# Adding DMAs put both expert choices of a token onto the shared expert's result, rows carry their expert weight, and the top-k tie count is joined to the mask

## The chip, the cores and the metric

One core of a Trainium2 chip runs the whole kernel. The metric is the device time of one execution in microseconds (us). The profile's span runs from the first to the last instruction of one profiled execution, and stands 1.7 us below that execution's own time.

## The reference

Two layers over x of shape (2, 1024, 256), all float32. The first is attention with a bias for each head, then a second, small attention, added to x. The second layer, which this case is about, is a mixture of experts followed by a routed feed-forward block:

```
scores = softmax((h @ wt.T + g @ wg.T) / 2)              # 8 experts, 2048 tokens
topk_w, topk_idx = top_k(scores, 2); topk_w /= topk_w.sum(-1) + 1e-20
y_all[e] = (leaky(h @ w_gate[e]) * (h @ w_up[e])) @ w_down[e]
y = sum_k topk_w[k] * y_all[topk_idx[k]]                 # two experts for each token
y = y + (leaky(h @ sw_gate) * (h @ sw_up)) @ sw_down     # shared expert
s = y @ w_router                                         # one score for each token
top_idx = top_k(s, 768 of the 1024 of its batch)         # earlier token first on a tie
out = h + where(chosen, gelu(y @ w_block), y)
```

Here h is the sum from the first layer, called X1 in the kernel.

## The kernel before

Everything is one program with an instruction stream for each engine and semaphores between them. The tokens are 16 tiles of 128 rows (NT = 16), 8 for each of the two batches (TB = 8); four tiles are a quarter (TT = 4, NC_ = 4). The last part of the program, which the change touches, goes through these stages:

1. **Routing.** TensorE turns X1 and computes the expert logits. VectorE takes the softmax and the two best experts of each token (top_s holds their two scores), and from counts that TensorE makes it works out a slot for each choice in a list sorted by expert (SI). The slots are cut into NBK = 39 blocks of 128 rows, each for one expert. EBI names the expert of each block. At its end, behind EXPERT_IDS, VectorE works out the two normalised weights of each token into W2 (R1 is the reciprocal of their sum).
2. **Scatter to XS.** XS is a table in DRAM of 39 x 128 rows of 257 numbers: 256 of the token and its home, the row number in YS to which its result goes. It is filled with padding early on (PZ, whose home is out of bounds). AI holds the same 257 numbers for each token in SBUF. POOL writes the homes of the first choices with an iota and issues 16 indirect DMAs (line 2369), then does the same in two halves for the second choices (line 2378); a memset of a scratch tile stands between two of them. Meanwhile TensorE, VectorE and ScalarE compute the shared expert, and its result is Y.
3. **Block loop.** SyncE loads block b from XS into XB, which is a ring of 6. TensorE turns it, multiplies it by the gate and up weights of its expert, turns the product and multiplies it by w_down. VectorE copies the homes into IB (line 2724) and computes the leaky product in three instructions. ScalarE copies out of PSUM three times a block, last the result into YB (line 2612). POOL scatters YB to YS by IB (line 2386). YS has a row for each token and choice.
4. **Combine.** SyncE waits until all scatters have landed and then loads YS back a quarter at a time into YR, which has two buffers (line 2327, 1 MB each, both choices). VectorE computes Y = YR * W2 + Y for each tile and choice: 32 instructions (line 2748). As each tile's Y is whole, POOL writes Z = X1 + Y (line 2392; Z lies in WGU).
5. **Scores.** For each quarter TensorE turns Y (result_turned, line 2534), multiplies by the router weights (line 2542) and turns the scores again (own_scores, line 2549); ScalarE copies FT and SR. Then through_block multiplies the quarters by w_block (line 2557), ScalarE applies gelu into GE, and POOL takes Y off GE (line 2395).
6. **Choice of 768 of 1024.** For each batch b, compare(b) on VectorE has one instruction for each tile q that compares the tile's own scores with all scores from tile q on (GT, bfloat16, with the count of larger ones in cnt, line 2761), and one for the ties inside the tile: equal and earlier, by the mask low (eqj, line 2764). masks_counted on TensorE sums the columns of GT for the tiles before q (line 2573). choose(b) puts the counts together into sel, and finish(b) computes Z = GE * sel + Z (line 2782); SyncE writes each quarter of Z out (line 2331). VectorE's order is compare(0), compare(1), choose(0), finish(0), choose(1), finish(1). TensorE counts the masks of batch 0 after the first quarter of through_block and those of batch 1 after the last.

Of the kernel before, what the change touches and what calls it, by code (L numbers as in the profile page):

```python
# [5 lines left out]
F32 = mybir.dt.float32  # L6
BF16 = mybir.dt.bfloat16
U8 = mybir.dt.uint8
ALU = mybir.AluOpType
# [3 lines left out]
P = 128  # L13
# [20 lines left out]
RING = 6  # L34
# [51 lines left out]
def program(nc, x, bias1, cond, mask, g_in, null_bias, wq1, wkv1, wo1, g_out, wq2T, bq2, wk2T, bk2, wv2T,  # L86
            bv2, gamma, wtT, wgT, w_gate, w_up, w_down, sw_gate, sw_up, sw_down, w_router, w_block, out):
    top = ExitStack()
    with top:
# [23 lines left out]
        AI = tensor(top, "AI", [P, NT, D + 1])  # L113
# [54 lines left out]
        XS = nc.dram_tensor("XS", (NBK * SLOTS, D + 1), F32, kind="Internal").ap()  # L168
# [3 lines left out]

        def pad_row(pool, PZ):

            pool.memset(PZ[:, 0:D], 0.0)
            pool.memset(PZ[:, D:D + 1].bitcast(I32), PAD).then_inc(s_pz, 1)

        def pad_slots(sp, PZ):

            sp.wait_ge(s_pz, 1)  # L180
            sp.dma_start(XS.rearrange("(a p) d -> p a d", p=P),
                         PZ[:, :].unsqueeze(1).broadcast_to([P, NBK * SUB, D + 1])).then_inc(s_pre, 16)
# [370 lines left out]
        def mix_few():  # L553
# [8 lines left out]
            with ExitStack() as st:  # L562
# [35 lines left out]
                PZ = tensor(st, "PZ", [P, D + 1])  # L598
# [1506 lines left out]
        with nc.If(early != 0):  # L2105
# [12 lines left out]
            with ExitStack() as st:  # L2118
                PZ = tensor(st, "PZ", [P, D + 1])
# [32 lines left out]
        with ExitStack() as s3:  # L2152
            W2 = tensor(s3, "W2", [P, 2, NT])
# [5 lines left out]
            with ExitStack() as st:  # L2159
# [41 lines left out]
                XB = [tensor(st, f"XB{i}", [P, SUB, D + 1]) for i in range(RING)]  # L2201
                YB = [tensor(st, f"YB{i}", [P, SUB, D]) for i in range(RING)]
                IB = tensor(st, "IB", [P, NBK, SUB], I32)
                XT = [tensor(st, f"XT{i}", [P, KD, SLOTS]) for i in range(2)]
                HT = [tensor(st, f"HT{i}", [P, SLOTS]) for i in range(2)]
                YR = [tensor(st, f"YR{i}", [P, TT, 2, D]) for i in range(2)]
# [7 lines left out]
                eqj = tensor(st, "eqj", [P, 4, P])  # L2214
                cnt = tensor(st, "cnt", [P, NT, 2])
                need = tensor(st, "need", [P, TB])
                rank = tensor(st, "rank", [P, NT])
# [38 lines left out]
                s_yr = [sem(st, f"s_yr{i}") for i in range(2)]  # L2256
                s_y = sem(st, "s_y")
# [45 lines left out]

                def used(i, b):

                    return 16 * SUB * (b // RING + 1)

                @blk.sync
                def _(sp):
# [11 lines left out]
                    for i in range(RING):  # L2321
                        sp.wait_ge(s_ys[i], 16 * SUB * len(range(i, NBK, RING)))
                    picks = YS.rearrange("(t p k) d -> p t k d", p=P, k=2)
                    for c in range(NC_):
                        if c >= 2:
                            sp.wait_ge(s_y, 2 * TT * (c - 1))
                        sp.dma_start(YR[c % 2][:, :, :, :], picks[:, TT * c:TT * c + TT, :, :]).then_inc(s_yr[c % 2], 16)
# [7 lines left out]
                def _(pool):  # L2335
# [35 lines left out]
                    for g in range(2):  # L2371
# [3 lines left out]
                        pool.wait_ge(s_i1, g + 2)  # L2375
# [22 lines left out]
                def _(pe):  # L2398
# [128 lines left out]
                    def result_turned(c):  # L2527
                        pe.wait_ge(s_y, 2 * TT * (c + 1))
# [39 lines left out]
                    def masks_counted(b):  # L2568
                        for q in range(1, TB):
                            t = b * TB + q  # L2570
                            pe.wait_ge(s_gt, t)
                            for a in range(q):
                                mm = pe.matmul(larger(t), GT[a][:, (q - a) * P:(q - a + 1) * P], one_b[:, :],
                                               start=a == 0, stop=a == q - 1)
# [9 lines left out]
                def _(act):  # L2584
# [9 lines left out]
                    for i in range(NBK + 3):  # L2594
# [13 lines left out]
                        if b >= 0:  # L2608
# [3 lines left out]
                            act.copy(YB[b % RING][:, :, :], result(b)[:, 0:SUB * D].rearrange("p (n d) -> p n d", d=D)).then_inc(yb_done, 1)  # L2612
# [13 lines left out]
                def _(dve):  # L2626
# [196 lines left out]
```

## Time and profile before

| what | us |
|---|---|
| runs, median (lowest to highest) | 388.48 (386.22 to 388.92) |
| the profiled execution's own time | 387.94 |
| its span | 386.2 |

| engine | busy us | share of the span |
|---|---|---|
| TensorE | 306.6 | 79% |
| VectorE | 207.0 | 54% |
| POOL (GpSimd) | 182.3 | 47% |
| ScalarE | 135.9 | 35% |

The shares are means over stages that differ. The block loop runs from 258 to 326 us of the span and the combine, the scores and the choice from 330 to the end. A matmul's busy time counts its wait in the engine's own pipeline; the granted clock is given as a share of TensorE's full clock.

### The profile page before, as it was taken

What the parts mean: (1) busy time and instruction counts of PE and PEld (TensorE: products, weight loads), DVE (VectorE), ACT (ScalarE), POOL (GpSimd) and SP (SyncE); (2) the same over time, 40 slices, a digit from 0 to 9 for tenths busy, and PEclk for the clock granted to TensorE, in tenths of its full rate; (3) what the DMA queues carried; (4) which work ended last, traced back from release to release, by engine and by line L of the source; (5) the groups of instructions that cost most, each with busy time, mean ns of one, the idle gap of its engine ahead of it and who ended that gap; (6) DMA issues with size and microseconds to landing.
All of it is one profiled execution on the core that took longest, in us unless ns stands there. A gap on an engine that the chain in (4) does not pass through costs nothing.

```text
span 386.2 us, 5777 instructions
## 1 busy us (share of the span) xinstructions
PE 306.6 (79%) x1625; PEld 209.6 (54%) x1625; DVE 207.0 (54%) x730; ACT 135.9 (35%) x428; POOL 182.3 (47%) x306
## 2 busy tenths in 40 slices
PE   0499999988998978977692999719999997068990
PEld 0246767655774735443531665418888885035680
DVE  0724555521742237796458344504555553199996
ACT  1146676753111166572210000003555554014440
POOL 1308998863020000167404878732666666166380
PEclk9999999999999685798896799968999999558996
DMA  4779950000019800000100222243555441642006
GB/s 129 218 188 276 309 151 3 2 0 1 2 48 299 186 0 0 3 0 0 29 1 35 88 98 82 92 125 98 161 158 165 146 126 43 207 133 98 0 2 218
DMA packets 36186, 37.84 MB, mean 98 GB/s; under 512 B 5423, under 2 KB 31792, under 8 KB 36147
## 3 DMA queue, kind: packets, MB, share of 16 engines
q1 hardware_dynamic: 31762, 28.90, 26.5%
q0 software_dynamic: 3408, 8.41, 6.2%
q8 instruction: 17, 0.28, 0.3%
q10 hardware_dynamic: 976, 0.08, 0.2%
q14 instruction: 23, 0.18, 0.2%
HBM read 21.74 MB, written 16.55 MB: 99 GB/s over the span
## 4 chain that ended last, share of the span: by engine, by line
PE 22%; POOL 11%; DVE 9%; DMA 5%; issue 4%; ACT 1%; DVEq 0%; POOLq 0%; SPq 0%
PE psU L2489 9%; POOL XS L2369 4%; PE psY L2507 4%; POOL XS L2378 4%; DVE Y L2748 3%; DMA YR<-YS 3%; PE psG L2479 2%; POOL pause L2358 2%; DVE WGU L2782 2%; DVE GT L2761 2%; PE psY L2499 1%; PE psU L2557 1%; PE psG L2413 1%; PE psU L2413 1%; DVE eqj L2764 1%
## 5 line engine op out<-in xcount | busy, mean ns | idle before, releaser
L2386 POOL DMA_INDIRECT YS<-YB,IB x39 | 38.4, 984 | 36.3 <-issue 23.6
L2489 PE MATMUL psU<-WGU,XT 128*128 x156 | 42.1, 394 | 0.1
L2599 ACT COPY XT<-psG 128x256 f32<-128x256 f32 x39 | 14.7, 377 | 64.5 <-PE psG L2479 64.5
L1195 POOL TENSOR_SCALAR UU<-UU,rs 128x257 f32<-128x257 f32 x32 | 29.8, 931 | 0.0
L2489 PEld LDWEIGHTS psU<-WGU,XT 128*128 128x128 f32 x156 | 27.7, 198 | 2.8 <-issue 0.5
L1360 ACT ACTIVATE UU<-UU,nm 128x129 f32<-128x129 f32 x64 | 28.4, 453 | 0.7 <-DVE nm L1469 0.7
L1469 DVE CUSTOM_DVE_ANT_0 UU<-psS,BI 128x129 f32<-128x129 f32 x64 | 19.1, 356 | 17.2 <-PE psS L1248 17.2
L1194 POOL TENSOR_SCALAR UU<-UU,rs 128x129 f32<-128x129 f32 x32 | 19.6, 612 | 16.6 <-DVE rs L1479 16.4
L2369 POOL DMA_INDIRECT XS<-AI,SI x16 | 15.7, 981 | 23.1 <-DVE SI L2688 18.9
L2732 DVE TENSOR_SCALAR LK<-psU 128x128 f32<-128x128 f32 x39 | 11.4, 292 | 26.6 <-PE psU L2489 26.1
L2748 DVE SCALAR_TENSOR_TENSOR Y<-YR,W,Y 128x256 f32<-128x256 f32 x32 | 18.2, 640 | 12.5 <-DMA YR<-YS 12.5
L857 POOL TENSOR_TENSOR T<-Vn,wn 128x128 f32<-128x128 f32 x8 | 3.0, 401 | 46.4 <-DVE wn L953 46.3
L2424 PE MATMUL psY<-SD,HH 128*128 128x256 f32 x64 | 17.1, 415 | 7.9 <-DVE HH L2714 7.9
L2507 PE MATMUL psY<-WD,HT 128*128 x78 | 23.3, 382 | 0.0
L2479 PE MATMUL psG<-ident,XB 128*128 128x128 f32 x78 | 15.5, 285 | 9.4 <-DMA XB<-XS 9.4
L2424 PEld LDWEIGHTS psY<-SD,HH 128*128 128x128 f32 x64 | 13.1, 207 | 12.8 <-issue 10.3
L2392 POOL TENSOR_TENSOR WGU<-AI,Y 128x256 f32<-128x256 f32 x16 | 13.0, 840 | 14.4 <-DVE Y L2748 14.4
L1487 DVE COPY PT<-psTt 128x384 f32<-128x384 f32 x16 | 8.9, 555 | 20.3 <-PE psTt L1319 20.3
L930 DVE CUSTOM_DVE_ANT_0 UU<-psS,RA,NL 128x256 f32<-128x256 f32 x32 | 13.7, 480 | 10.4 <-ACT RA L797 9.6
L2479 PEld LDWEIGHTS psG<-ident,XB 128*128 128x128 f32 x78 | 11.4, 148 | 13.8 <-issue 10.2
L2606 ACT COPY HT<-psY 128x128 f32<-128x128 f32 x39 | 10.3, 265 | 22.3 <-PE psY L2499 21.7
L2534 PE MATMUL psG<-ident,Y 128*128 128x128 f32 x32 | 6.0, 349 | 14.9 <-DVE Y L2748 14.9
(313 smaller groups left out, 740.8 us busy)
## 6 DMA issues: line engine op xcount, KB each, us to landing
XS<-PZ SPq DMA_DIRECT2D x1, 5011.5 KB, 21.2
XB<-XS SPq DMA_DIRECT2D x39, 128.5 KB
YR<-YS SPq DMA_DIRECT2D x4, 1024.0 KB, 5.5
BI<-in_bias SPq DMA_DIRECT2D x4, 512.0 KB, 8.8
out_dram<-WGU SPq DMA_DIRECT2D x4, 512.0 KB, 3.0
X<-in_x SPq DMA_DIRECT2D x2, 768.0 KB, 9.8
BI<-in_bias SPq DMA_DIRECT2D x4, 256.0 KB, 8.0
Wo<-in_wo SPq DMA_DIRECT2D x1, 1024.0 KB, 6.9
```

The lines of the kernel that those rows point to most:

```text
L1194: pool.tensor_scalar(U[:, he, 0:W1], U[:, he, 0:W1], rs[:, d, 2 * he:2 * he + 1], None, ALU.mult)
L1195: pool.tensor_scalar(U[:, he, W1:WU], U[:, he, W1:WU], rs[:, d, 2 * he + 1:2 * he + 2], None, ALU.mult).then_inc(n_done, 1)
L1360: act.activation(U[:, he, cols], U[:, he, cols], ACT.Exp, scale=-1.0, bias=nm[:, d, n:n + 1], accum_out=rs[:, d, n:n + 1]).then_inc(exp_do ...
L1469: dve.tensor_tensor_reduce(out=U[:, he, cols], in0=psS[2 * (d % 2) + he][:, cols], in1=BI[:, h, cols], scale=-1.0, scalar=-NEG, op0=ALU.ad ...
L2369: pool.indirect_dma_start(XS[:, :], bass.IndirectOffsetOnAxis(ap=SI[:, 0, t:t + 1], axis=0), AI[:, t, :], None).then_inc(s_g0[t // TB], 16)
L2378: pool.indirect_dma_start(XS[:, :], bass.IndirectOffsetOnAxis(ap=SI[:, 1, t:t + 1], axis=0), AI[:, t, :], None).then_inc(s_g1, 16)
L2386: pool.indirect_dma_start(YS[:, :], bass.IndirectOffsetOnAxis(ap=IB[:, b, n:n + 1], axis=0), YB[i][:, n, :], None, bounds_check=2 * NTOK - ...
L2424: mm = pe.matmul(psY[c % 2][:, t, :], HH[n % 2][:, t * P:(t + 1) * P], SD[:, m, :], start=m == 0 and t % 2 == 0, stop=m == NS_ - 1, skip_g ...
L2479: mm = pe.transpose(psG[b % 2][:, (k * SUB + n) * P:(k * SUB + n + 1) * P], XB[b % RING][:, n, k * P:(k + 1) * P], ident[:, :])
L2489: mm = pe.matmul(psU[b % 2][:, n * D:(n + 1) * D], XT[b % 2][:, k, n * P:(n + 1) * P], WGU[:, k, bass.ds(which[b], 1), :].rearrange("p a m ...
L2507: mm = pe.matmul(result(b)[:, n * D:(n + 1) * D], HT[b % 2][:, n * P:(n + 1) * P], WD[:, bass.ds(which[b], 1), :].rearrange("p a d -> p (a ...
L2748: dve.scalar_tensor_tensor(out=Y[:, t, :], in0=YR[c % 2][:, t % TT, k, :], scalar=W2[:, k, t:t + 1], in1=Y[:, t, :], op0=ALU.mult, op1=ALU ...
```

## The change

- **Weights.** The two weights of each token are computed earlier. That of the first choice goes straight into a new column of AI (share), that of the second into W2, and POOL copies W2 into share before the second choices of a half are scattered. AI, XS, XB and PZ get rows of 258 numbers.
- **Block loop.** VectorE copies the weight of each row into BW. ScalarE scales the result by it while it copies it to YB.
- **Combine.** YR and VectorE's 32 multiply-adds are gone, and so are SyncE's loads. POOL waits until all scatters have landed and then issues eight DMAs of 512 KB that add YS to Y in SBUF, each for a quarter c and a choice k, in the order (0,0) (1,0) (0,1) (2,0) (1,1) (3,0) (2,1) (3,1). The second of a quarter waits until its first has landed. TensorE, POOL and VectorE wait for the DMAs of their quarter.
- **Z.** VectorE adds X1 and Y for tiles 0 to 7, POOL for tiles 8 to 15.
- **Ties.** Inside a tile, the comparison is multiplied by the mask upper and written into GT, so that TensorE counts its columns as well. With `ahead` (the number of earlier rows in the tile) taken off `need`, the two counts give the rank with ties. The wide comparison of tile q begins at tile q + 1, and tile 7 has none. There are 36 small matmuls for each batch, in place of 28.

```diff
-            W2 = tensor(s3, "W2", [P, 2, NT])
+            W2 = tensor(s3, "W2", [P, NT])
+            share = AI[:, :, D + 1:D + 2].rearrange("p t o -> p (t o)")
@@ gpsimd
+                        pool.tensor_copy(share[:, TB * g:TB * g + TB], W2[:, TB * g:TB * g + TB]).then_inc(s_i1, 1)
+                        pool.wait_ge(s_i1, 2 * g + 3)
...
-                    for t in range(NT):
-                        pool.wait_ge(s_y, 2 * TT * (t // TT) + TT + t % TT + 1)
+                    for i in range(RING):
+                        pool.wait_ge(s_ys[i], 16 * SUB * len(range(i, NBK, RING)))
+                    pool.wait_ge(y_done, NC_)
+                    picks = YS.rearrange("(t p k) d -> p t k d", p=P, k=2)
+                    for c, k in ((0, 0), (1, 0), (0, 1), (2, 0), (1, 1), (3, 0), (2, 1), (3, 1)):
+                        if k:
+                            pool.wait_ge(s_ys[c], summed(c, 1))
+                        pool.dma_start(Y[:, TT * c:TT * c + TT, :], picks[:, TT * c:TT * c + TT, k, :], accum_op=ALU.add
+                                       ).then_inc(s_ys[c], 16)
+                    for t in range(TB, NT):
+                        pool.wait_ge(s_ys[t // TT], summed(t // TT, 2))
                         pool.tensor_tensor(Z[:, t, :], X1[:, t, :], Y[:, t, :], ALU.add).then_inc(pool_done, 1)
@@ scalar
-                            act.copy(YB[b % RING][:, :, :], result(b)[:, 0:SUB * D].rearrange("p (n d) -> p n d", d=D)).then_inc(yb_done, 1)
+                            act.wait_ge(s_ib, b + 1)
+                            act.activation(YB[b % RING][:, 0, :], result(b)[:, 0:D], ACT.Copy, scale=BW[:, b:b + 1]
+                                           ).then_inc(yb_done, 1)
@@ vector, routing
+                    chain(dve.scalar_tensor_tensor(out=R1[:, :], in0=top_s[:, 0, :], scalar=1e-20, in1=top_s[:, 1, :],
+                                                   op0=ALU.add, op1=ALU.add), True)
+                    chain(dve.reciprocal(R1[:, :], R1[:, :]), True)
                     dve.wait_ge(s_pe, PE_TOTAL)
                     dve.tensor_copy(TOT[:, :], total).then_inc(s_route, 1)
+                    chain(dve.tensor_tensor(share, top_s[:, 0, :], R1[:, :], ALU.mult))
+                    chain(dve.tensor_tensor(W2[:, :], top_s[:, 1, :], R1[:, :], ALU.mult))
                     dve.wait_ge(s_pe, PE_PLACES)
...
+                    dve.wait_ge(s_con, 10)
+                    chain(dve.tensor_reduce(ahead[:, :], low[:, :], AX_X, ALU.add), True)
+                    chain(dve.tensor_tensor(need[:, :], need[:, :], ahead[:, 0:1].broadcast_to([P, TB]), ALU.subtract), True)
@@ vector, block loop
+                            chain(dve.tensor_copy(BW[:, b:b + 1], XB[b % RING][:, 0, D + 1:D + 2]))
@@ vector, combine and compare
-                    for c in range(NC_):
-                        tiles = range(TT * c, TT * c + TT)
-                        dve.wait_ge(s_yr[c % 2], 16 * (c // 2 + 1))
-                        for k in range(2):
-                            for t in tiles:
-                                if k:
-                                    dve.wait_ge(s_y, 2 * TT * c + t % TT + 1)
-                                dve.scalar_tensor_tensor(out=Y[:, t, :], in0=YR[c % 2][:, t % TT, k, :], scalar=W2[:, k, t:t + 1],
-                                                         in1=Y[:, t, :], op0=ALU.mult, op1=ALU.add).then_inc(s_y, 1)
...
-                            dve.tensor_scalar(GT[q][:, :], SR[:, b, q * P:N], own, 0.0, ALU.is_gt, ALU.add,
-                                              accum_out=cnt[:, t, 0:1]).then_inc(s_gt, 1)
-                            after(3)
-                            chain(dve.scalar_tensor_tensor(out=eqj[:, count[0] % 4, :], in0=SR[:, b, q * P:(q + 1) * P],
-                                                           scalar=own, in1=low[:, :], op0=ALU.is_equal, op1=ALU.mult,
-                                                           accum_out=cnt[:, t, 1:2]))
+                            if q + 1 < TB:
+                                chain(dve.tensor_scalar(GT[q][:, P:], SR[:, b, (q + 1) * P:N], own, 0.0, ALU.is_gt, ALU.add,
+                                                        accum_out=cnt[:, t, 0:1]))
+                            dve.scalar_tensor_tensor(out=GT[q][:, 0:P], in0=SR[:, b, q * P:(q + 1) * P], scalar=own,
+                                                     in1=upper[:, :], op0=ALU.is_gt, op1=ALU.mult,
+                                                     accum_out=cnt[:, t, 1:2]).then_inc(s_gt, 1)
...
+                    for t in range(TB):
+                        dve.wait_ge(s_ys[t // TT], summed(t // TT, 2))
+                        chain(dve.tensor_tensor(Z[:, t, :], X1[:, t, :], Y[:, t, :], ALU.add))
                     compare(0)
                     compare(1)
```

## Rows read from the trace of the kernel before

**Rows 1.** The page, part 4: shares of the chain that ended last.

```profile
PE 22%; POOL 11%; DVE 9%; DMA 5%; issue 4%; ACT 1%; DVEq 0%; POOLq 0%; SPq 0%
```

**Rows 2.** Windows: stretch, length, busy of each engine, clock, DMA share, GB/s.

```profile
310.00:320.00 10.00, 10.00 (x58) 8.46 (x57) 5.81 (x26) 5.70 (x19) 6.13 (x7) 1.00 0.36 109
...
330.00:340.00 10.00, 0.00 (x0) 0.00 (x0) 3.54 (x8) 0.00 (x0) 1.39 (x2) 0.50 0.61 211
340.00:350.00 10.00, 8.38 (x25) 5.29 (x26) 9.49 (x17) 2.92 (x5) 6.50 (x9) 0.52 0.61 203
```

**Rows 3.** The chain in order of time, from 325: start, us, what.

```profile
328.29 2.07 DMA YS<-YB,IB
...
330.48 5.52 DMA YR<-YS
...
353.33 2.23 DVE Y L2748 x3
```

**Rows 4.** Timeline from 346: start, us, engine, line, operation.

```profile
355.60 1.09 PE L2534 MATMUL psG<-ident,Y 128*128 128x128 f32 x8 [0.40 <-DVE Y L2748]
355.65 1.28 DVE L2761 TENSOR_SCALAR_CACHE_REDUCE GT<-SR,SC 128x1024 bf16<-128x1024 f32 x1
...
356.86 0.35 DVE L2764 SCALAR_TENSOR_TENSOR eqj<-SR,SC,low 128x128 f32<-128x128 f32 x1
...
360.08 0.41 PE L2549 MATMUL psY<-ident,SR 1*128 1x1 f32 x4 [0.68 <-ACT SR L2619]
...
374.83 4.20 DVE L2782 SCALAR_TENSOR_TENSOR WGU<-X,sel,WGU 128x256 f32<-128x256 f32 x8
...
375.12 0.84 PE L2573 MATMUL psG<-one_b,GT 128*128 128x1 bf16 x28
...
378.96 0.16 DVE L2772 TENSOR_REDUCE rank<-cnt 128x8 f32<-128x16 f32 x1
...
379.55 3.26 DVE L2782 SCALAR_TENSOR_TENSOR WGU<-X,sel,WGU 128x256 f32<-128x256 f32 x8
```

**Rows 5.** Timeline from 196: the routing on VectorE.

```profile
203.02 0.29 DVE L2672 COPY TOT<-psY 128x128 f32<-128x128 f32 x1 [0.98 <-PE psY L2449]
...
204.02 0.29 DVE L2675 TENSOR_TENSOR CMP<-psY,fill_f 128x128 f32<-128x128 f32 x1 [0.70 <-PE psY L2455]
...
207.99 0.25 DVE L2697 RECIPROCAL R<-R 128x16 f32<-128x16 f32 x1
```

**Rows 6.** Timeline from 229, POOL: the iota before a half of the second choices.

```profile
230.70 0.17 POOL L2373 IOTA AI<- 128x8 int32 x1
```

**Rows 7.** Groups by line, 258 to 326: busy us, mean ns, idle before.

```profile
L2612 ACT COPY YB<-psY 128x256 f32<-128x256 f32 x38 | 14.1, 372 | 6.5 <-PE psY L2507 5.9 <-issue 0.7
...
L2732 DVE TENSOR_SCALAR LK<-psU 128x128 f32<-128x128 f32 x39 | 11.4, 292 | 26.6 <-PE psU L2489 26.1 <-issue 0.5
...
L2724 DVE COPY IB<-XB 128x1 int32<-128x1 int32 x39 | 5.6, 144 | 8.3 <-DMA XB<-XS 8.3
```

**Rows 8.** The chain in order of time: two blocks next to each other.

```profile
318.30 0.86 PE psU L2489 x4
...
319.93 0.88 PE psU L2489 x4
```

**Rows 9.** Groups by line, 330 to 386.2: busy us, mean ns, idle before.

```profile
L2748 DVE SCALAR_TENSOR_TENSOR Y<-YR,W,Y 128x256 f32<-128x256 f32 x32 | 18.2, 640 | 12.5 <-DMA YR<-YS 12.5
```

**Rows 10.** Windows of 2 us, TensorE: busy, granted clock, DMA share, GB/s.

```profile
334.00:336.00 2.00, 0.00 (x0) 0.50 1.01 354
```

**Rows 11.** The tile YS: POOL's scatters, ns min, median, max.

```profile
L2386 POOL DMA_INDIRECT YS<-YB,IB x39: 983/983/996, 267.3 to 328.3; - x39
```

**Rows 12.** Windows of 2 us, TensorE, as rows 10: the granted clock.

```profile
328.00:330.00 2.00, 0.00 (x0) 0.78 0.03 1
...
340.00:342.00 2.00, 1.21 (x6) 0.50 0.16 17
...
348.00:350.00 2.00, 1.84 (x10) 0.60 1.04 385
```

More of the change, by code:

```diff
@@ L2200, in program @@
                 EBI = tensor(st, "EBI", [1, NBK], I32)
-                XB = [tensor(st, f"XB{i}", [P, SUB, D + 1]) for i in range(RING)]
+                XB = [tensor(st, f"XB{i}", [P, SUB, D + 2]) for i in range(RING)]
                 YB = [tensor(st, f"YB{i}", [P, SUB, D]) for i in range(RING)]
                 IB = tensor(st, "IB", [P, NBK, SUB], I32)
+                BW = tensor(st, "BW", [P, NBK])
                 XT = [tensor(st, f"XT{i}", [P, KD, SLOTS]) for i in range(2)]
                 HT = [tensor(st, f"HT{i}", [P, SLOTS]) for i in range(2)]
-                YR = [tensor(st, f"YR{i}", [P, TT, 2, D]) for i in range(2)]
                 wr_c = tensor(st, "wr_c", [P, KD])
@@ L2213, in program @@
                 GT = [[tensor(st, f"GT{i}{q}", [P, (TB - q) * P], BF16) for q in range(TB)] for i in range(1)][0]
-                eqj = tensor(st, "eqj", [P, 4, P])
                 cnt = tensor(st, "cnt", [P, NT, 2])
                 need = tensor(st, "need", [P, TB])
+                ahead = tensor(st, "ahead", [P, 1])
                 rank = tensor(st, "rank", [P, NT])
@@ L2302, in larger, with summed @@
                     return psG[t // TB][:, t % TB:t % TB + 1]
+                def summed(c, choices):
+                    return 16 * (SUB * len(range(c, NBK, RING)) + choices)
                 def used(i, b):
@@ L2568, in masks_counted @@
                     def masks_counted(b):
-                        for q in range(1, TB):
+                        for q in range(TB):
                             t = b * TB + q
-                            pe.wait_ge(s_gt, t)
-                            for a in range(q):
+                            pe.wait_ge(s_gt, t + 1)
+                            for a in range(q + 1):
                                 mm = pe.matmul(larger(t), GT[a][:, (q - a) * P:(q - a + 1) * P], one_b[:, :],
-                                               start=a == 0, stop=a == q - 1)
+                                               start=a == 0, stop=a == q)
                             mm.then_inc(s_cs, 1)
@@ L2693, in _ @@
                     dve.tensor_scalar(EBI[:, :], EBF[:, :], float(E - 1), None, ALU.min).then_inc(s_route, 1)
-                    chain(dve.scalar_tensor_tensor(out=R1[:, :], in0=top_s[:, 0, :], scalar=1e-20, in1=top_s[:, 1, :],
-                                                   op0=ALU.add, op1=ALU.add), True)
-                    chain(dve.reciprocal(R1[:, :], R1[:, :]), True)
-                    for k in range(2):
-                        chain(dve.tensor_tensor(W2[:, k, :], top_s[:, k, :], R1[:, :], ALU.mult))
                     dve.wait_ge(s_wb, 32)
@@ L2703, in _ @@
                         dve.tensor_copy(wr_m[:, k, :], wr_c[:, k:k + 1].broadcast_to([P, P])).then_inc(s_wr, 1)
-                    chain(dve.tensor_scalar(need[:, :], exp_f[:, 0:TB], -float(P), float(TOPK), ALU.mult, ALU.add))
+                    dve.wait_ge(s_con, 10)
+                    chain(dve.tensor_reduce(ahead[:, :], low[:, :], AX_X, ALU.add), True)
+                    chain(dve.tensor_scalar(need[:, :], exp_f[:, 0:TB], -float(P), float(TOPK), ALU.mult, ALU.add), True)
+                    chain(dve.tensor_tensor(need[:, :], need[:, :], ahead[:, 0:1].broadcast_to([P, TB]), ALU.subtract), True)
                     chain(dve.memset(cnt[:, :, :], 0.0), True)
```

36 lines of the change are left out of this document (13 added, 23 removed).

## Prediction

> **What bounds the kernel now.** I read the shares of the chain that ended last first [rows 1], to see that no engine holds more than 22% of the span on it: the kernel is a row of stages with a different limit in each. The windows by stage [rows 2] show which. In the loop over the 39 blocks TensorE is busy 10 of 10 us. From 330 to 340 it does nothing while the DMA engines carry 211 GB/s; from 340 on VectorE is the full one, 9.5 of 10 us.
>
> The chain in order of time [rows 3] gives the tail: the last scatter to YS is down at 330.36, the first 1 MB of YR takes 5.5 us, and VectorE, which weights and adds 32 times, ends with Y at 355.56. I call T3 the time at which the last quarter of Y is whole: 355.56 now, 25.2 us after the last scatter. What follows is in the timeline [rows 4]. The turning of that quarter starts at 355.60 and its own scores end at 360.49: 4.95 us. From there through_block and the mask counts fill TensorE to 375.96: 15.5 us. VectorE is later: its two compares and choose(0) need 355.65 to 374.8 and finish(0) another 4.2, so choose(1) starts at 378.96 although its counts are there at 375.96. finish(1) ends at 382.81 and the span, with the last output, at 386.2, 3.4 us on. T3 to end is 30.65 us, and 3.0 of them are VectorE alone.
>
> **Part by part.** *Weights into the rows.* R1 and the reciprocal move from behind EXPERT_IDS to before the copy of TOT, which waits 0.98 us for TensorE; the products go before CMP, which waits 0.70 us. The reciprocal is 0.25 us [rows 5] and the others are no longer, so each pair is 0.5 us at most and lies under its wait: nothing; without that cover 1.0 us. The reduction of low and the subtraction for need take the place of the four removed instructions there, while POOL's scatters set the end of that stage. POOL gains a copy of 128x8 in each half of the second choices, on the scatter chain that the block loop waits for. The iota of that shape is 0.17 us [rows 6]: 0.2 us each with its issue, 0.4 us in all, from 0 to 1. Rows of 258 instead of 257 numbers are 0.4% more bytes: nothing.
>
> *In the block loop.* VectorE copies one more column a block, 0.144 us like the IB copy; it waits 26.1 us over the 39 blocks (0.67 each) for TensorE there [rows 7], so it is hidden; without the cover it would be 39 x 0.144 = 5.6 us. ScalarE's YB is a scaled activation in place of a copy of 0.372 us [rows 7]. A block takes 1.63 us [rows 8]. Its new wait for s_ib is for a copy made blocks ahead. Nothing.
>
> *What replaces YR.* Removed: four plain loads of 1 MB and 32 multiply-adds, 18.2 us of VectorE [rows 9]. Added: eight adding transfers of 512 KB, all issued by POOL behind its last scatter. The start is 330.36 + the 0.4 of the two POOL copies = 330.8. The trace has no adding transfer, so two prices are open. (a) Data, d. Plain loads ran at 354 GB/s with the DMA engines full [rows 10]: 1.5 us for 512 KB, the low bound, if adding is free. An adding transfer reads a row in DRAM and one in SBUF and writes one: two reads in turn give d = 3.0, two reads and a write in turn 4.5, the high bound. I take 3.0, since reading and writing do overlap in the plain load that keeps the engines full. (b) POOL's issue, G. A scatter of 128 rows holds POOL 0.983 us [rows 11]; a transfer of 512 rows costs from 0.98 (all fixed) to 3.9 (all per row). I take 2.0, nearer the fixed end, because the scatter's length hardly varies (983 to 996 ns) and because it has to fetch row numbers, which a direct transfer doesn't. Behind its issue a scatter lands in 2.07 - 0.98 = 1.09 us [rows 3, 11], of which 0.37 is data: 0.7 us fixed.
>
> The Trainium skill (Collectives: The Full Stack, "The bandwidth ceiling: the fold count and why AG ≠ RS ≠ AR") says that an add in a DMA engine costs two source reads on one read ring, so that its rate is half. It speaks against the change; by it d is twice the plain 1.5. No row here can show it yet. The skill (DMA: Bandwidth & Descriptors, "Anatomy of one DMA — SWDGE (gpsimd) path") says too that many descriptors go out before their cost shows; by that alone G stays near the scatter's 0.98 and T3 comes 1 us earlier than below.
>
> In the written order, with G = 2.0 and d = 3.0: (0,0) has its data at 335.8 and lands at 336.5; only then (0,1) is issued, while (1,0) moves until 338.8. From there the data follow each other without a hole: (0,1) 341.8, (2,0) 344.8, (1,1) 347.8, (3,0) 350.8, (2,1) 353.8, (3,1) 356.8, since each wait ends while another transfer moves. Quarter 0 of Y is whole at 342.5, quarter 1 at 348.5, T3 = 357.5: 1.95 us later than now.
>
> *TensorE before T3.* After idle time the granted clock is 0.50 (the 1.2 GHz level); it rises in the window of 348 to 350, some 8 us after work begins at 340.8 [rows 12]. In those 8 us TensorE turned and scored about 1.3 quarters; at full clock a quarter is some 3.7 us of its chain with ScalarE (the 4.95 us after T3 less its last overlaps). Begun at 342.5 it can have the last own scores at 342.5 + 8.2 + 2.7 x 3.7 = 360.7. T3 + 4.95 = 362.45 is later: the transfers decide. Idle holes before T3 could let the clock fall again, as at 328 to 330; I add 0.5 us.
>
> *After T3.* Z of tiles 0 to 7 becomes VectorE's, at most 8 x 0.57 us as the multiply-add [rows 9], done while it waits for quarter 1's scores. A compare loses its 1024-wide form (355.65 to 356.86 by spacing, 1.2 us): the widths are now 896 down to 128, and the mask product takes the place of eqj at the same 128 columns. Two compares take 374.1 - 355.65, 9.2 each; they become 8.0. So compare(1) is done at 362.6 + 8.0 = 370.6 and finish(0) at 370.6 + 0.7 + 4.2 = 375.5, and VectorE now waits for TensorE: 362.45 + 15.5 + 0.24 (eight more small counts) = 378.2. Then 0.05 + 0.59 (choose) + 3.26 (finish) + 3.4 (output) = 385.5, and 386.0 with the clock's 0.5, against 386.2. From T3 to the end it is 28.0 in place of 30.65 us: 2.7 won behind T3, 1.95 lost before it.
>
> **The sum** goes against the span of 386.2; the profiled execution took 387.94 us and the median of the runs is 388.48, 0.5 above it. A change of -0.2 gives 388.3.
>
> **The rivals.** *A, adding is cheap and the lost work of VectorE counts.* With d = 1.5 and G = 0.98 quarter 0 is whole at 337.1 and T3 = 344.8, but TensorE, beginning at its low clock, then sets the end: 337.1 + 8.2 + 10.0 = 355.3 for the last own scores, and 355.3 + 15.74 + 0.64 + 3.26 + 3.4 = 378.3: 380.6 as a median. It is faster by over 1% (end below 382.3) while d is below about 2.7. For it: VectorE is the full engine from 340 on [rows 2], and the 5.5 us before its first tile are idle for it. Against it: the second read has to go somewhere.
>
> *B, POOL's issue becomes the bound.* With G = 3.9, above d, the eight follow at POOL's pace: 330.8 + 8 x 3.9 + 3.7 = 365.7, end 393.7, and 395.2 with 1.5 us for a clock that falls in the holes: 397.5. It decides from G = 3.0 on, where it passes d. For it: 128 rows already hold POOL 0.98 us, and the eight issues are serial. Against it: the constant length of the scatter.
>
> *C, adding runs at a third of the plain rate.* d = 4.5: T3 = 330.8 + 2 + 36 + 0.7 = 369.5, end 397.5, as a median 399.8. Slower by over 1% begins at d = 3.5.
>
> *D, the block loop grows* by the 5.6 us above: end 391.6, median 393.9; it decides once the wait of 0.67 us is gone, and 0.144 doesn't fill it. That the adding transfers are hidden anyway can't be: TensorE does nothing from 330 to 340 [rows 2] and has nothing else before Y.
>
> **How the numbers follow.** Forecast (d 2.7 to 3.5, G below d): 0.36, own range 385 to 392. A: 0.33. B: 0.15. C and dearer transfers: 0.13. D: 0.03. Within 1%, about the least that can be told from no change here, 0.36; faster 0.33; slower 0.31. Cases of both signs hold most of the chance; the range takes A from its floor on (380) and of B and C what lies up to 400, leaving out about 0.15.
>
> **What would show it.** Right: eight transfers that end about 3 us apart; the first turned tile near 342.5, the last quarter's near 357.6; a compare of 8.0 us; 28.0 us from T3 to the end; VectorE waiting for the mask counts before choose(1). A shows as spacings below 2.7 us and a TensorE at low clock without holes; B as POOL issues of over 3 us back to back; C as spacings of over 3.5 us with short issues; D as blocks of over 1.63 us. What would make it wrong altogether: a last scatter well behind 328.3, or a clock of 0.50 that lasts into through_block, up to 4 us.

## The result and the profile after

| | before | after |
|---|---|---|
| median of 20 runs each, us | 388.43 (385.38 to 392.27) | 391.77 (387.37 to 397.54) |
| ratio after to before, with its 95% interval | | 1.0068 [1.0043, 1.0093] |
| the profiled execution's own time | 387.94 | 390.65 |
| its span | 386.2 | 388.9 |

The change makes the kernel 0.7% slower. The forecast was 388.3 us, 0.2 faster, where about 2.6 us slower was measured; the time lies in the range of 380 to 400, and within 1% of no change. A ratio here and below leaves out executions over 1.5% above the fastest of their kernel, while a median is over all of them.

**The transfers.** The chain of waits of after in order of time (start, us, what), which answers [rows 3]:

```profile
329.27 0.98 DMA YS<-YB,IB
330.25 1.16 issue
...
332.01 5.92 DMA Y<-YS
337.93 0.28 issue
338.21 5.83 DMA Y<-YS
344.04 0.14 issue
344.17 1.96 PE psG L2541 x8
```

(0,0) takes 5.92 us from its issue to its landing, part of it with (1,0) beside it, and (0,1), issued at 338.21 while (1,0) moves, lands 5.83 us after that. So quarter 0 is whole at 344.1 (342.5 was forecast), and T3, read from the start of the last quarter's turning, is 358.7 (357.5). The tile YS of after (ns min, median, max of one) answers [rows 11], and the windows of 2 us (TensorE's busy time, granted clock, DMA share, GB/s) answer [rows 10, 12]:

```profile
L2384 POOL DMA_INDIRECT YS<-YB,IB x39: 982/982/999, 268.3 to 329.3; - x39
L2395 POOL DMA_DIRECT2D Y<-YS x8: 1263/1350/1862, 332.0 to 352.7; - x8
```

```profile
334.00:336.00 2.00, 0.00 (x0) 0.50 0.97 142
338.00:340.00 2.00, 0.00 (x0) 0.50 1.23 195
340.00:342.00 2.00, 0.00 (x0) 0.50 0.98 133
346.00:348.00 2.00, 1.32 (x3) 0.50 1.23 196
352.00:354.00 2.00, 1.84 (x9) 0.80 1.22 195
354.00:356.00 2.00, 1.96 (x11) 1.00 0.80 102
356.00:358.00 2.00, 1.61 (x8) 1.00 1.12 177
```

Where the stream is whole it moves 195 GB/s, with the 512 KB of a transfer counted once: 524,288 bytes / 195 = 2.7 us. At 340 to 342 and at 354 to 356 it has holes. Shorter windows show the start of the stream and the first hole:

```profile
334.20:334.40 0.20, 0.00 (x0) 0.50 0.93 97
...
339.50:340.00 0.50, 0.00 (x0) 0.50 1.17 184
340.00:340.30 0.30, 0.00 (x0) 0.50 0.38 51
340.30:340.60 0.30, 0.00 (x0) 0.50 0.85 99
```

The first transfer is issued at 332.01 and its data move from 334.2 on, 2.2 us later. (1,0) has only some 2 us of data left when (0,1) is issued at 338.21, and that one too needs over 2 us until its data flow. So the stream thins out at 340.0. The hole at 354 to 356 is of the same kind: (3,1) can be issued only at 352.68, when (3,0) has landed.

**The block loop** is what it was. The groups by line from 258 to 326 answer [rows 7], and in TensorE's timeline two blocks are still 1.63 us apart, as in [rows 8]:

```profile
L2620 ACT ACTIVATE YB<-psY,BW 128x256 f32<-128x256 f32 x37 | 17.5, 474 | 6.2 <-PE psY L2514 6.1 <-issue 0.2
L2744 DVE TENSOR_SCALAR LK<-psU 128x128 f32<-128x128 f32 x39 | 11.4, 292 | 23.2 <-PE psU L2496 22.8 <-issue 0.5
```

```profile
317.42 1.03 PE L2496 MATMUL psU<-WGU,XT 128*128 x4
...
319.05 1.03 PE L2496 MATMUL psU<-WGU,XT 128*128 x4
```

ScalarE's scaled copy takes 474 ns in place of 372, and VectorE still waits 22.8 us for TensorE.

**The tail.** The timeline of after from 362 answers [rows 4]:

```profile
363.20 0.40 PE L2556 MATMUL psY<-ident,SR 1*128 1x1 f32 x4 [0.68 <-ACT SR L2628]
...
364.12 0.15 DVE L2758 COPY SC<-psY 128x8 f32<-128x8 f32 x1
...
367.09 1.04 PE L2580 MATMUL psG<-one_b,GT 128*128 128x1 bf16 x36
...
368.26 1.15 DVE L2765 TENSOR_SCALAR_CACHE_REDUCE GT<-SR,SC 128x896 bf16<-128x896 f32 x1 [3.99 <-PE psG L2580]
...
369.60 10.24 POOL L2402 TENSOR_TENSOR X<-X,Y 128x256 f32<-128x256 f32 x12 [1.12 <-ACT X L2632]
...
376.64 5.07 DVE L2785 SCALAR_TENSOR_TENSOR WGU<-X,sel,WGU 128x256 f32<-128x256 f32 x8
...
378.44 1.04 PE L2580 MATMUL psG<-one_b,GT 128*128 128x1 bf16 x36
...
381.63 0.15 DVE L2775 TENSOR_REDUCE rank<-cnt 128x8 f32<-128x16 f32 x1
...
382.27 3.25 DVE L2785 SCALAR_TENSOR_TENSOR WGU<-X,sel,WGU 128x256 f32<-128x256 f32 x8
```

The own scores end at 363.60, 4.9 us after T3 as before. VectorE has the last of them in SC at 364.27, and then stands idle for 3.99 us. compare(1) starts only at 368.26, when TensorE has counted the masks of batch 0. It is 7.6 us long, finish(0) 5.07, and choose(1) starts at 381.63 although its counts ended at 379.48. VectorE is still what comes last.

### The profile page after: what moved, and what is told of

It is laid out like the page before. It is cut to its first block and busy times, and to the rows that moved or that the text cites. A ratio compares the mean times of both kernels' runs of the same rounds, so it can differ in the third digit from the quotient of the medians.

```text
span 388.9 us, 5828 instructions
## 1 busy us (share of the span) xinstructions
PE 306.7 (79%) x1641; PEld 210.2 (54%) x1641; DVE 192.6 (50%) x743; ACT 139.6 (36%) x428; POOL 185.4 (48%) x309
## 5 line engine op out<-in xcount | busy, mean ns | idle before, releaser
L2496 PE MATMUL psU<-WGU,XT 128*128 x156 | 41.2, 387 | 0.1
L2366 POOL DMA_INDIRECT XS<-AI,SI x16 | 15.8, 985 | 24.7 <-DVE SI L2702 20.6
L2744 DVE TENSOR_SCALAR LK<-psU 128x128 f32<-128x128 f32 x39 | 11.4, 292 | 23.2 <-PE psU L2496 22.8
L2620 ACT ACTIVATE YB<-psY,BW 128x256 f32<-128x256 f32 x39 | 18.5, 474 | 6.6 <-PE psY L2514 6.3
L2376 POOL DMA_INDIRECT XS<-AI,SI x16 | 15.7, 980 | 4.4 <-POOL pause L2355 3.1
L740 PE MATMUL psTt<-ident,UU 128*128 128x128 f32 x64 | 12.6, 345 | 5.6 <-ACT UU L814 3.6
```

The lines of the kernel that those rows point to most:

```text
L2366: pool.indirect_dma_start(XS[:, :], bass.IndirectOffsetOnAxis(ap=SI[:, 0, t:t + 1], axis=0), AI[:, t, :], None).then_inc(s_g0[t // TB], 16)
L2376: pool.indirect_dma_start(XS[:, :], bass.IndirectOffsetOnAxis(ap=SI[:, 1, t:t + 1], axis=0), AI[:, t, :], None).then_inc(s_g1, 16)
L2496: mm = pe.matmul(psU[b % 2][:, n * D:(n + 1) * D], XT[b % 2][:, k, n * P:(n + 1) * P], WGU[:, k, bass.ds(which[b], 1), :].rearrange("p a m ...
L2620: act.activation(YB[b % RING][:, 0, :], result(b)[:, 0:D], ACT.Copy, scale=BW[:, b:b + 1]).then_inc(yb_done, 1)
```

## How the executions are compared

The executions of one kernel differ by several us before the changed part begins. The routing (the work up to there is the same) started at 193.4 to 200.5 us in these profiles, with TensorE's clock at 0.50 for shorter or longer in the attention stage, around 124 to 185 us. The profiles of e6 and e7 are of executions of 390.02 and 390.79 us, in which it started only at 200.5 and 200.4. So the profiles are compared from the issue of the last scatter on (the time of [rows 3], 328.29). Each row of spans in the table, in us, is one profile:

| kernel | last scatter to last own scores | own scores to end | sum | ratio to before, 95% |
|---|---|---|---|---|
| before | 32.20 | 25.71 | 57.91 | |
| after | 34.33 | 25.30 | 59.63 | 1.0068 [1.0043, 1.0093] |
| after, again | 34.91 | 25.30 | 60.21 | 1.0179 [1.0136, 1.0222] |
| after, third | 34.54 | 25.33 | 59.87 | 1.0086 [1.0046, 1.0127] |
| e1_own_masks | 37.73 | 23.09 | 60.82 | 1.0032 [0.9987, 1.0076] |
| e3_before_ties_own | 31.50 | 24.51 | 56.01 | 0.9975 [0.9936, 1.0014] |
| e5_rows_only | 30.52 | 25.38 | 55.90 | 0.9965 [0.9926, 1.0005] |
| e6_rows_own | 30.45 | 24.57 | 55.02 | 0.9919 [0.9879, 0.9959] |
| e7_hybrid_own | 29.74 | 26.14 | 55.88 | 0.9928 [0.9894, 0.9963] |
| e10_hybrid_warm | 29.5 | 26.6 | 56.2 | 0.996 [0.9906, 1.0014] |
| e4_plain_loads | 30.70 | 25.25 | 55.95 | one execution |
| e11_no_subtract | 30.57 | 23.12 | 53.69 | one execution |
| e8_order | 38.91 | 25.31 | 64.22 | 1.0299 [1.0254, 1.0344] |
| e9_after_warm | 35.28 | 25.30 | 60.58 | 1.0166 [1.0107, 1.0226] |

Of the profile's 2.7 us, 1.55 came before the routing, where the kernels do the same work; routing to last scatter gave 0.57 back; last scatter to T3 cost 2.14 and T3 to the end gave 0.42 back. The last two stretches together are the 59.63 - 57.91 = 1.7 us of the table, and they are 2.0 to 2.3 in the two other profiles of after. The stretch from the routing to the last scatter's issue took 132.36 us in before and 131.79 in after, but 133.00 and 132.90 in the two others and 132.87 in e5 (below), which also has the weights in the rows. So the 0.57 are no gain of the change; the earlier weights and longer rows cost about 0.5 there in most profiles, and with them the two others come to 2.9 and 2.5 us, near the 2.6 of the medians. The three ratios of after (1.0068, 1.0179 of only five executions, 1.0086) differ: the second lies outside the intervals of the others. That after is slower is certain, by how much only to 1 us or more.

## The experiments

**Does compare(1) wait for the shared masks?** The theory: GT has one set of tiles for both batches, so compare(1) has to wait (s_cs) until TensorE has counted batch 0, behind the first quarter of through_block. e1 gives batch 1 a set of its own in the kernel after:

```diff
-                GT = [[tensor(...) for q in range(TB)] for i in range(1)][0]
+                GT = [[tensor(...) for q in range(TB)] for i in range(B)]
...
-                        if b:
-                            dve.wait_ge(s_cs, b * TB)
```

> The changed kernel with a second set of GT tiles, so that compare(1) no longer waits for TensorE's mask counts of batch 0. Theory 1 (the won time behind T3 was lost at this wait, because TensorE counts those masks only after the first quarter of through_block): compare(1) starts 5.0 us after T3 instead of 9.6, finish(0) ends before TensorE's last counts, and from T3 to the end it is 28.2 us instead of 30.2; about 2.0 us faster than the changed kernel, ratio to before about 1.002. Rival 2 (VectorE loses it to POOL's subtractions running beside it, which lengthen the mask products and finish(0)): the compare moves forward but T3 to end stays above 29.5 us, ratio stays near 1.007.

Timeline of e1, from the last own scores:

```profile
365.70 0.41 PE L2556 MATMUL psY<-ident,SR 1*128 1x1 f32 x4 [0.68 <-ACT SR L2628]
...
366.35 1.15 DVE L2763 TENSOR_SCALAR_CACHE_REDUCE GT<-SR,SC 128x896 bf16<-128x896 f32 x1
...
374.81 6.96 DVE L2783 SCALAR_TENSOR_TENSOR WGU<-X,sel,WGU 128x256 f32<-128x256 f32 x8
...
380.94 1.04 PE L2580 MATMUL psG<-one_b,GT 128*128 128x1 bf16 x36
...
382.09 0.16 DVE L2775 TENSOR_TENSOR rank<-rank,psG 128x8 f32<-128x8 f32 x1 [0.24 <-PE psG L2580]
```

The wait is gone: compare(1) starts 0.24 us after the own scores, choose(1) waits for TensorE's counts, and from the own scores to the end it is 23.09 us, where the prediction had 28.0 - 4.95 = 23.05. This confirms both the cause and the size of the missed term: 25.30 - 23.09 = 2.2 us. The size carries a remark: in this profile compare(0) was done 1.7 us before the own scores. In after it is done 0.5 us behind them (364.12). Without the wait compare(1) would start 0.7 us behind the own scores there, in place of 0.24, and an estimate from that puts the tail at 23.4 us and the wait at 1.9 to 2.2. In this profile the gain is spent again around T3, as TensorE's windows show:

```profile
354.00:356.00 2.00, 0.95 (x8) 1.00 0.99 156
356.00:358.00 2.00, 1.71 (x8) 0.55 0.66 103
358.00:360.00 2.00, 2.00 (x4) 0.50 0.00 0
360.00:362.00 2.00, 2.00 (x9) 0.50 0.00 0
```

TensorE was at 2.4 GHz, stood idle for half of 354 to 356 while it waited for a quarter, and fell to 1.2 GHz; the own scores came 8.2 us after T3 in place of 4.9. So T3 to the end is 31.3 us where 28.2 was expected, by a cause that neither theory had. Over twelve executions e1 is at 1.0032, 0.4% or 1.4 us better than after. That is a part of 2.2; the intervals allow all of it, and also none. So the cause of the longer tail is shown in the profiles, but the gain of the whole kernel isn't clear of the noise.

**The ties and the second set alone.** e3 makes the same edits to the kernel before: joined ties, ahead, 36 counts, a GT set for each batch. Weights and YR stay.

> The kernel before, with its plain loads and multiply-adds, plus the joined ties and a second set of GT tiles; no adding DMAs, rows as before. Theory 1: T3 stays 25.2 us behind the last scatter, compare(1) follows compare(0) without a hole, T3 to end 28.2 us instead of 30.65; ratio to before 0.993 to 0.994. Rival 2: T3 to end above 29.5 us, ratio 0.997 or more.

56.01 us against 57.91, and a ratio of 0.9975, whose interval includes no gain. compare(1) starts at 360.68 without a wait, but finish(0) grows to 6.07 us and takes back part of what the earlier start gives. T3 to the end is 29.4 us, 1.2 less than before and between what the two theories had (28.2, over 29.5).

**Why finish(0) grows.** Its eight products and POOL's GE = GE - Y run side by side, and both read SBUF twice. In after the last four of the eight start when POOL is done, in e1 all eight are beside it. They don't wait for POOL's results: in after the subtractions of batch 0 were over at about 373.0, before finish(0) began, and in e1 the last of them at about 375.5, two us before its product's turn (both times an estimate, from twelve subtractions in 10.24 us). e11 takes POOL's subtraction out of e6 (below):

```diff
-                    for t in range(NT):
-                        pool.wait_ge(s_ge, t + 1)
-                        pool.tensor_tensor(GE[:, t, :], GE[:, t, :], Y[:, t, :], ALU.subtract).then_inc(pool_done, 1)
```

> As e6_rows_own without POOL's 16 subtractions GE - Y (left out, so that the output isn't the reference's); it prices what they do to VectorE beside them. Rival 2: finish(0) takes 3.3 us in place of 6.0, the mask products 0.34 in place of up to 0.8 us, and from the last own scores to the end 23.1 us, TensorE's own pace, in place of 24.6. Without contention: finish(0) stays at 6.0.

Timeline of e11:

```profile
367.81 3.26 DVE L2791 SCALAR_TENSOR_TENSOR WGU<-X,sel,WGU 128x256 f32<-128x256 f32 x8
...
374.06 0.16 DVE L2782 TENSOR_TENSOR rank<-rank,psG 128x8 f32<-128x8 f32 x1 [2.91 <-PE psG L2578]
```

3.26 us with POOL idle, 5.07 in after, 6.02 in e6 and 6.96 in e1: the same eight instructions. finish(1) has POOL idle beside it in every kernel and takes 3.25 or 3.26 us in all of them. With finish(0) at 3.26 VectorE has 2.91 us to spare before choose(1). The Trainium skill (SBUF — State Buffer, "SBUF: two separate sides") says that VectorE and GpSimd share a pair of ports under an exclusive lock, and that a VectorE operation with two SBUF inputs contends for it with a GpSimd operation that reads SBUF. The runs agree: the 896-wide comparison, with one SBUF tile, takes 1.15 us at 368.26 in after, where POOL pauses, and at 353.42 in e10 (below) beside a full POOL, while the mask product of two tiles varies from 0.34 to 0.80 in after.

**What does the adding cost?** e4 is the kernel after without the addition, so the eight transfers overwrite Y:

```diff
-                        ... picks[:, TT * c:TT * c + TT, k, :], accum_op=ALU.add
+                        ... picks[:, TT * c:TT * c + TT, k, :]
```

> The changed kernel with the addition taken out of the eight transfers of POOL: they are plain loads of the same rows to the same places in Y (the sums of the two choices and of the shared expert are left out). Theory 1 (adding reads twice, 2.7 us a transfer against 1.5): transfers follow each other in about 1.5 us where they queue, POOL's issue stays 1.3 us, first issue to T3 falls from 26.7 to about 18 us. Rival 2 (POOL's queue with its 1 KB packets is the limit, adding or not): spacing stays 2.6 to 2.7 us and T3 doesn't move.

Its tile YS, and a window of full stream:

```profile
L2395 POOL DMA_DIRECT2D Y<-YS x8: 748/752/830, 332.2 to 346.5; - x8
```

```profile
334.00:336.00 2.00, 0.00 (x0) 0.50 0.93 330
```

From the first issue to T3 it is 18.3 us, with the adding 26.7: 8.4 us, 1.05 for each transfer. An addition takes the rate from 330 to 195 GB/s. The rule of the Trainium skill weighed in the prediction (Collectives: The Full Stack, "The bandwidth ceiling: the fold count and why AG ≠ RS ≠ AR"), half the rate, is a little harsh here: 0.55 to 0.59 of 330 to 354. POOL's issue is 0.75 us plain and 1.35 adding, where it was expected to stay. But the 8.4 us aren't what the end would gain: e4's own scores come 9.6 us after T3, because TensorE begins at 341.0 at its low clock and is itself the last. 30.70 against 34.33 is 3.6 us.

**Weights in the rows without the adding DMAs.** e5 keeps rows, scaling and ties of after, but SyncE loads YR as before and VectorE adds:

```diff
+                    for c in range(NC_):
+                        dve.wait_ge(s_yr[c % 2], 16 * (c // 2 + 1))
+                        for k in range(2):
+                            for t in tiles:
+                                ... dve.tensor_tensor(Y[:, t, :], Y[:, t, :], YR[c % 2][:, t % TT, k, :], ALU.add)
```

> The changed kernel with its combine put back: SyncE loads YR, VectorE adds YR to Y (now a plain addition, since the rows carry their weight), POOL adds X1 for all tiles; weights in the rows, scaling on ScalarE and joined ties stay. Theory 1 (the early weights and POOL's two copies cost 0.4 to 1.0 us up to the last scatter; a plain addition is cheaper than the multiply-add of 0.57 us): last scatter 0.4 to 1.0 us later than before, T3 22 to 25 us after it, tail as in the changed kernel, ratio 0.99 to 1.00. Rival 2 (the addition costs what the multiply-add did, two reads from SBUF each): T3 stays 25.2 us behind the last scatter, ratio 1.00 to 1.002.

Timeline of e5:

```profile
343.05 4.06 DVE L2761 TENSOR_TENSOR Y<-Y,YR 128x256 f32<-128x256 f32 x8 [0.73 <-DMA YR<-YS]
...
361.48 1.15 DVE L2775 TENSOR_SCALAR_CACHE_REDUCE GT<-SR,SC 128x896 bf16<-128x896 f32 x1 [2.01 <-PE psG L2581]
```

Eight plain additions take 4.06 us (the multiply-adds of [rows 9] with their overlaps 18.2 / 4 = 4.6), and last scatter to own scores is 30.52 us, 1.7 better than before and 3.8 better than after. So the weights in the rows help in this stretch, with about 0.5 us lost before it, and the ratio of 0.9965 just includes no gain. The adding DMAs cost 3.7 us more than VectorE's additions, in total 59.63 - 55.90. The 2.01 us wait for the shared masks stands here too. e6 is e5 with the second set:

> Weights in the rows, scaling on ScalarE, joined ties, SyncE's loads with a plain addition on VectorE, and a second set of GT tiles. Theory 1 (the wait for batch 0's mask counts is worth 2.0 us behind the own scores, less what POOL's subtractions take back from VectorE): from the last own scores to the end 24.5 us or less in place of 25.4, ratio 0.992 to 0.995. Rival 2: 25.4 us, ratio 0.9965 as without the second set.

It is 55.02 us, and 0.9919 as a ratio; but the median of all its ten executions is 389.0, that of before beside it 387.69, so I count it as possibly, not surely, better than before. Against e5 the second set shortens the tail by only 0.8 us (25.38 to 24.57), because finish(0) takes 6.02 us in place of 5.06.

**The order of the transfers.** e8 changes one line of after:

```diff
-                    for c, k in ((0, 0), (1, 0), (0, 1), (2, 0), (1, 1), (3, 0), (2, 1), (3, 1)):
+                    for c, k in ((0, 0), (1, 0), (2, 0), (3, 0), (0, 1), (1, 1), (2, 1), (3, 1)):
```

> The changed kernel with the eight adding transfers in the order of choices: all four quarters of choice 0, then all four of choice 1, so that no transfer waits for one still under way. Theory A (the holes behind the second and before the last transfer cost 2.0 us of the 26.7 between first issue and T3): T3 comes 24.7 us after the first issue. But quarter 0 is whole only at about the fifth transfer, 16 us after the first issue in place of 12, and then TensorE at its low clock has all four quarters before it: the last own scores come later than T3 + 4.9, about T3 + 8; end 0 to 2 us later than the changed kernel, ratio 1.006 to 1.013. Rival B (T3 alone counts): 2 us faster, ratio about 1.002.

TensorE's timeline and a window of e8:

```profile
349.87 1.94 PE L2541 MATMUL psG<-ident,Y 128*128 128x128 f32 x8 [22.65 <-DMA Y<-YS]
352.49 3.71 PE L2549 MATMUL psY<-FT,wr_m 128*128 128x512 f32 x4 [0.68 <-ACT FT L2626]
...
367.79 0.40 PE L2556 MATMUL psY<-ident,SR 1*128 1x1 f32 x4 [0.68 <-ACT SR L2628]
```

```profile
352.00:354.00 2.00, 1.51 (x2) 0.50 1.24 198
```

The stream has no holes. It thins out at 356.0 and the last packets move until 357.0, so T3 is at most 25.0 us after the first issue in place of 26.7. Yet the kernel is 3.0% slower than before: the first quarter is whole only at 349.87, TensorE begins there at 1.2 GHz with four quarters of chain ahead, and the own scores come over 11 us after T3 (368.19), where 8 was expected. The two us or so that the holes of after cost are a fair price for an early quarter 0.

**Would a TensorE kept busy help?** e9 puts 36 matmuls whose result nobody reads into after's idle stretch before the first turning:

```diff
+                    for n in range(36):
+                        pe.matmul(psU[0][:, 0:D], ident[:, :], WB[:, 0, :], start=True, stop=True)
```

> The changed kernel with 36 matmuls on TensorE, whose results nobody reads, between the block loop and the first turned tile, so that it doesn't idle there. Theory 3 (part of the loss is TensorE at 1.2 GHz until 352, and a second fall of its clock in some executions): the clock stays at 1.00 from 326 on, quarter 0 is scored 3 us sooner, the last own scores come 4.9 us after T3 in every execution, the spread of the times shrinks; the median falls by 0 to 2 us because T3 itself is set by the transfers. Rival: T3 to end 30.2 us and a ratio as without the matmuls, 1.004 to 1.009.

No: 60.58 us and 1.0166. In after the transfers set T3 and the own scores follow them by 4.9 us whatever the clock was before; and it fell again while TensorE waited (0.76, 0.50 and 0.88 in the windows of 2 us from 350). Besides, 3.5 us pass here from the last scatter's issue to the first transfer's, 2.7 in after. e10 (below) shows the same beside e7: 2.8 and 2.2 us to SyncE's first load. With unread matmuls the last scatter was reported down later in both; why is open.

**Half and half.** e7 is e6 with the first two quarters loaded by SyncE and added by VectorE, and the last two by POOL's adding DMAs, so that both run side by side. e10 is e7 with 24 unread matmuls.

> As e6_rows_own, but only quarters 0 and 1 are loaded by SyncE and added by VectorE; quarters 2 and 3 are added to Y by four adding transfers of POOL meanwhile. Theory 1 (an adding transfer of 512 KB takes the DMA engines 2.75 us and VectorE none, so that the two ways side by side shorten the combine): T3 about 22.5 us behind the last scatter's issue in place of 25.6; TensorE, which begins at 1.2 GHz, then sets the last own scores, about 30 us behind it (30.45 in e6_rows_own); ratio 0.989 to 0.994. Rival (the transfers share the engines and the first loads come late): own scores later than 31.5 us, ratio 0.997 or more.

> As e7_hybrid_own with 24 matmuls on TensorE between the block loop and the first turned tile, so that it doesn't idle there. Theory 3 (in this form TensorE's low clock, not T3, sets the last own scores): they come 27.5 us behind the last scatter in place of 30, 2 us faster. Rival: T3 sets them, under 1 us.

e7 is at 0.9928 [0.9894, 0.9963], and the median of all its twelve executions is 385.70 against 388.58: this one is faster than both kernels, than before by 0.7%. With the unread matmuls nothing more is won (0.996): the own scores come 29.5 us behind the last scatter, not 27.5. The timelines show what the hybrid pays, VectorE and POOL of e10:

```profile
353.42 1.15 DVE L2788 TENSOR_SCALAR_CACHE_REDUCE GT<-SR,SC 128x896 bf16<-128x896 f32 x1
354.49 5.39 DVE L2790 SCALAR_TENSOR_TENSOR GT<-SR,SC,upper 128x128 bf16<-128x128 f32 x1
```

```profile
349.04 10.68 POOL L2410 TENSOR_TENSOR WGU<-AI,Y 128x256 f32<-128x256 f32 x16
```

POOL, which writes Z of all 16 tiles here behind its last issue, runs 16 additions back to back until 359.72. One mask product, 0.34 us elsewhere, starts at 354.49 and ends at 359.88, 0.16 us after POOL. In e7 it is 4.70 us and ends 0.15 us after POOL. compare(1) then starts 5.4 and 5.9 us behind the own scores, where it is 2.7 in e6, and own scores to end are 26.1 and 26.6 us. A version with Z split as in after was not run.

**The kernel after, twice more.**

> The changed kernel once more, beside the others of this set. Both theories: from the last scatter's issue to T3 29.4 us, from T3 to the end 30.2 us; ratio to before 1.004 to 1.009. If TensorE's clock falls in the holes before T3, as it did with a second set of GT tiles, the last own scores come 7.9 instead of 4.9 us after T3.

> The changed kernel a third time, beside the faster forms: from the last scatter's issue to the end 59.6 to 60.2 us against 57.9 of before, unless TensorE's clock falls again before T3, which adds about 1 to 3 us. Ratio to before 1.005 to 1.018.

compare(1) waits in both (4.33 us until 366.06 in the first, 4.16 in the other), own scores to end are 25.30 and 25.33 us. The tail is the same in all three profiles of after, so it is no chance.

## Why the prediction was wrong

**The step that failed** is "compare(1) is done at 362.6 + 8.0 = 370.6 ... and VectorE now waits for TensorE", which gave 28.0 us from T3 to the end. compare(1) doesn't start at the own scores. It waits for masks_counted(0), which TensorE does behind the first quarter of through_block. The row stood in the trace of before, in the timeline behind [rows 4]:

```profile
364.93 1.28 DVE L2761 TENSOR_SCALAR_CACHE_REDUCE GT<-SR,SC 128x1024 bf16<-128x1024 f32 x1 [0.21 <-PE psG L2573]
```

That is T3 + 9.4, after only 0.21 us of idle time, because compare(0) began at T3 and ended at T3 + 9.0. In after compare(0) begins 2.1 us before T3 and is shorter, and the wait comes out of the shadow: T3 + 9.5 where I had T3 + 5.1. I had read the two compares as one block of VectorE's work and looked for what comes before neither. A second miss lies on top: finish(0) was carried over with its 4.20 us, though it moved deeper into POOL's subtractions (they end 1.9 us after its start in before, 3.2 in after) and took 5.07. T3 to the end became 30.2 us, 2.2 more than forecast, the largest term of the error.

**Before T3** the sum was 0.6 us short: 29.4 us from the last scatter's issue to T3, where 357.5 - 328.7 = 28.8 was forecast. From the first adding issue on it is 26.7 us, exactly the forecast's 2.0 + 8 x 3.0 + 0.7, but that is luck, by terms that cancel. Until the first data it is 2.2 us (2.0); the eight transfers at 2.7 are 21.6 (24.0); the holes are the rest, about 2.5 us, where "the data follow each other without a hole" was said; the end, from the last data at 358.3 to T3, is 0.4 (0.7). In the forecast's own times (0,1) had 0.3 us to spare before (1,0) was through (338.5 and 338.8), and a d of 2.7 used that up; besides, (0,0) and (1,0) moved side by side and not in turn. The 0.6 is POOL's start, which was put at the landing of the last scatter: that landed at 331.41 and the issue begins at 332.01. G is 1.35 us where 2.0 was taken, and at this d not the bound; another 0.85 us pass between its end and the first data, which the prediction had at nothing. The Trainium skill (DMA: Bandwidth & Descriptors, "Anatomy of one DMA — SWDGE (gpsimd) path") kept it near the scatter's 0.98; the measured time is nearer to that.

**What held.** The rate: d is in its bounds, and at 2.7 it stands just at the edge between the forecast's cases and rival A's. With it and G = 1.35 the written sum gives T3 = 330.8 + 1.35 + 21.6 + 0.7 = 354.5, three us sooner, which the holes and the later start took back; A's early quarter 0 (337.1) didn't come. Nor did B (issues over 3 us), C (spacings over 3.5) or D (1.63 us a block). Own scores 4.9 us after T3. A compare of 7.6 us (8.0). The 0.5 us for the clock wasn't spent in the three profiles of after, but in e1's 3.3 were. Routing start to the first turned block grew from 62.8 us to 63.1, 63.4 and 63.2 in the three profiles of after, near the 0.4 for POOL's copies.

**Added up**, from the profile: forecast 57.3 us from the last scatter's issue to the end, measured 59.63; +0.6 before T3, +1.7 behind it (2.2 less the 0.5 of clock). With the 2.2 us back, as e1 shows for its tail, after would be at about the time of before; no run shows that for the whole kernel, and e1's 1.0032 [0.9987, 1.0076] only allows it.

**Open** is how often TensorE's clock falls in the holes in executions without a profile. It did in e1's and e9's, not in after's three. The mean clock of an execution goes with its time: after took 387.4 to 389.0 us where it was 0.902 or 0.903, and 393.4 to 397.5 where it was 0.874 to 0.892. It was 0.892 or less in 9 of its 20 executions, and in 10 of 29 of before (beside e7), which is no clear difference. In which stages it was low can't be told without a trace.

## What to carry to other kernels

Work taken off an engine counts only up to the next wait on its path, and a wait that shows as 0.2 us of idle time can have 4 us behind it: for each instruction that would start earlier, ask what else it waits for and when that comes. Additions aren't free because the DMA makes them: here VectorE's plain additions under SyncE's loads were 3.7 us cheaper. A mix of both had the own scores 0.7 us sooner still but a longer tail; whether it is better than the additions alone isn't shown (0.9928 and 0.9919). And an instruction's duration isn't its own property where it shares ports with another engine: the same eight products took 3.26 to 6.96 us.

## What was unexpected in the hardware

- One VectorE product of two SBUF tiles took 4.70 and 5.39 us in place of 0.34 while POOL ran additions back to back, and ended 0.15 and 0.16 us after POOL's last. It waited out seven or eight POOL instructions of some 0.67 us. The Trainium skill (SBUF — State Buffer, "SBUF: two separate sides") has the lock held for one instruction; in these two profiles the wait was longer.
- A 512 KB transfer of 1 KB rows takes 2.7 us of a full stream when it adds (195 GB/s) and 1.5 to 1.6 when it doesn't (354 and 330); POOL's issue of it takes 1.35 and 0.75 us. With the addition the data take about 1.7 times and the issue 1.8 times as long.
- An indirect scatter of 128 rows holds POOL for 0.98 us, more than a plain direct transfer of 512 rows (0.75 us in e4).
